# A fused attention and expert kernel: unchained front, three one-bank score buffers, and the split of the maxima on GpSimd

### Which function is being tuned?

```python
xn = layernorm(x)
xh = xn[:, :, :64]
x1 = layernorm(xh + mha(xh, ...))             # 8 heads of 8, softmax over 2048 keys
xsh = holt(xn)[:, :, :64]                     # level, trend: a linear recurrence over time
x2 = layernorm(xsh + mha(xsh, ...))
y  = concatenate([x1, x2]);  s = layernorm(y + feed_forward(y))

scores = softmax(xn @ wg.T)                   # 32 experts in 8 groups
# keep the 4 groups with the largest maximum, then the 4 best experts in them;
# pos = running count of an expert's tokens; a token beyond the capacity is dropped
x = x + s * silu(expert_layer(xn))
# second layer: selective scan, feed-forward, as in the first ... not touched
```

### What does the change do?

It does four things. The recurrence is written as matmuls with precomputed matrices: `hz` gives the states at the start of all 16 tiles at once, `hs` carries them into the levels, so there is no step from tile to tile; ScalarE copies the states once, and the levels in four pieces. The normalisation's last step moves from VectorE to ScalarE, and a copy of the transposed tokens to GpSimd; TensorE starts before all constants are loaded. The routing on VectorE is rewritten: group ranks by 7 short comparisons of neighbours, masks in bf16 that are kept for later, and the splits of queries and keys come after it. In the attention, the scores have three buffers of one bank and the exponentials 64 instructions a unit, of 512 columns each; the split of the maxima goes from VectorE to GpSimd, whose queue is unrolled. The scattered rows of the experts are cleared in the first 8 units, where it was in the first 16.

```diff
-EXPS, TURN, AHEAD = 44, 37, 10
+EXPS, TURN, AHEAD = 64, 54, 10
+SLOTS = EXPS + 1
-def exp_blocks():
-...
+def bank_of(u, e):
+
+    return (SLOTS * u + e + (e > TURN)) % 3
+
+TURN_BANK = [(SLOTS * u + TURN + 1) % 3 for u in range(UNITS)]
...
 # VectorE, front
+            def factors_x(j):
+                mean, std = (mvx[:, TB * j:TB * (j + 1), i:i + 1] for i in range(2))
+                v.wait_ge(std_ready, j + 1)
+                link(v.reciprocal(std, std))
+                v.scalar_tensor_tensor(mean, mean, -1.0, std, ALU.mult, ALU.mult).then_inc(nrm_ready, 1)
...
+            for d in range(1, NG):
+                first, second = slice(0, NG - d), slice(d, NG)
+                link(v.tensor_tensor(beaten[:, :, first], GM[:, :, first], GM[:, :, second], ALU.is_ge))
+                link(v.tensor_tensor(rank[:, :, second], rank[:, :, second], beaten[:, :, first], ALU.add))
+                link(v.tensor_tensor(rank[:, :, first], rank[:, :, first], beaten[:, :, first], ALU.subtract))
...
             for k in range(KTOP):
...
-                link(v.tensor_tensor(T1, M, wk, ALU.is_equal))
-                link(v.tensor_tensor(T1, T1, exps, ALU.mult))
-                if k > 0:
-                    split_block(2 * k - 1)
-                link(v.tensor_reduce(EK[:, :, k:k + 1], T1.unsqueeze(2), X_AX, ALU.min))
-                link(v.tensor_tensor(T2, exps, ek, ALU.is_equal))
-                link(v.tensor_tensor(SEL, SEL, T2, ALU.add))
-                link(v.scalar_tensor_tensor(T2.rearrange("p t e -> p (t e)"), T2.rearrange("p t e -> p (t e)"), -4.0, M.rearrange("p t e -> p (t e)"), ALU.mult, ALU.add))
-                link(v.tensor_copy(M, T2))
-                if k < KTOP - 1:
-                    split_block(2 * k)
-            v.sem_inc(sel_done, 1)
-            split_block(NB - 2)
+                link(v.tensor_tensor(hots[4], M, wk, ALU.is_equal))
+                link(v.tensor_tensor(hots[4], hots[4], exps, ALU.mult))
+                link(v.tensor_reduce(EK[:, :, k:k + 1], hots[4].unsqueeze(2), X_AX, ALU.min))
+                link(v.tensor_tensor(hots[k], exps, ek, ALU.is_equal))
+                link(v.scalar_tensor_tensor(flat(M), flat(hots[k]), -4.0, flat(M), ALU.mult, ALU.add))
+            v.tensor_scalar(SEL, M, -2.5, None, ALU.is_lt).then_inc(sel_done, 1)
...
-            split_block(NB - 1)
-
+            for j in range(NB):
+                split_block(j)
...
 # VectorE, attention
-            def unit_max(uu, slot, trip):
+            def unit_max(uu):
...
                 v.wait_ge(mx_done, CHUNKS * (uu + 1))
-                link(v.tensor_reduce(nmx[:, 0, :], mxp[:, :, :], X_AX, ALU.max, negate=True))
-                if uu > 0:
-                    v.wait_ge(mt_ready, uu)
-                link(v.tensor_copy(spl[:, 0, :], nmx[:, 0, :]))
-                link(v.tensor_tensor(nmx[:, 1, :], nmx[:, 0, :], spl[:, 0, :], ALU.subtract))
-                link(v.tensor_copy(spl[:, 1, :], nmx[:, 1, :]))
-                v.tensor_tensor(spl[:, 2, :], nmx[:, 1, :], spl[:, 1, :], ALU.subtract).then_inc(spl_ready, 1)
+                after(v, spl_ready, uu)
+                v.tensor_reduce(nmx[:, 0, :], mxp[:, :, :], X_AX, ALU.max, negate=True).then_inc(nmx_ready, 1)
+                v.wait_ge(nmx_ready, uu + 1)
...
 # ScalarE
+            def norm_x(j):
+                act.wait_ge(nrm_ready, j + 1)
+                for t in range(TB * j, TB * (j + 1)):
+                    ins = act.activation(S0[:, t, :], X[:, t, :], ACT.Identity, bias=mvx[:, t, 0:1], scale=mvx[:, t, 1:2])
+                ins.then_inc(xn_ready, 1)
...
+            def level_out(q):
+                act.wait_ge(h_level, q + 1)
+                for b in range(B):
+                    ins = act.activation(XC[DH:P, b * S + q * 512:b * S + (q + 1) * 512], PS[b * DH:(b + 1) * DH, LEVEL[q], :], ACT.Copy)
+                ins.then_inc(h_out, 1)
...
-                    act.activation(probs[:, at:at + n * 512], EXB[e % 2][:, 0:n, :].rearrange("p a c -> p (a c)"), ACT.Exp,
+                    act.activation(probs[:, at:at + 512], PS[:, bank_of(u, e), :], ACT.Exp,
                                    scale=float(1.0 / np.sqrt(np.float32(DK)))).then_inc(exp_done, 1)
...
 # GpSimd
+            for j in range(NB):
+                pool.wait_ge(xnT_out, j + 1)
+                pool.tensor_copy(XC[0:DH, j * 512:(j + 1) * 512], XNT[0:DH, j * 512:(j + 1) * 512]).then_inc(xc_ready, 1)
...
+            def largest(uu):
+                pool.wait_ge(nmx_ready, uu + 1)
+                after(pool, mt_ready, uu)
+                plink(pool.tensor_copy(spl[:, 0, :], nmx[:, 0, :]))
+                plink(pool.tensor_tensor(nmx[:, 1, :], nmx[:, 0, :], spl[:, 0, :], ALU.subtract))
+                plink(pool.tensor_copy(spl[:, 1, :], nmx[:, 1, :]))
+                pool.tensor_tensor(spl[:, 2, :], nmx[:, 1, :], spl[:, 1, :], ALU.subtract).then_inc(spl_ready, 1)
...
+            def scatter(u):
...
+                        if i == 1 and n == 1:
+                            largest(u - 2)
+                        pool.indirect_dma_start(xe_d, bass.IndirectOffsetOnAxis(rows_s[i][:, n:n + 1], 0), xn_s[i][:, :], None,
...
 # TensorE
+            def holt(q):
+                for t in range(TB * q, TB * (q + 1)):
+                    hx = XN_B[:, :, t, 0:DH]
+                    mm = pe.matmul(PS[0:2 * TCH, 7, 0:P], hz[:, 2 * TCH * t:2 * TCH * (t + 1)], hx, start=(t == 0), stop=(t == TCH - 1))
+                if q == TCH // TB - 1:
+                    mm.then_inc(h_state, 1)
+                for t in range(TB):
+                    for b in range(B):
+                        pe.matmul(PS[b * DH:(b + 1) * DH, LEVEL[q], t * P:(t + 1) * P], XN_B[:, b, TB * q + t, 0:DH], cst[:, 0:P], start=(t == 0), stop=False)
+
+            def carry(q):
+                pe.matmul(PS[:, LEVEL[q], :], hsb[:, :], hs[:, q * 512:(q + 1) * 512], start=False, stop=True).then_inc(h_level, 1)
...
-                for e, (first, blocks) in enumerate(EXP):
-                    after(pe, exp_done, EXPS * u + e - 1)
-                    if e == TURN + 2 and not final:
+                for e in range(EXPS):
+                    after(pe, exp_done, EXPS * u + e - 2 + (TURN < e <= TURN + 2))
+                    if e == TURN + 3 and not final:
                         pe.wait_ge(mt_out, u + 2)
...
                     if e == TURN and not final:
-                        turn_max(u + 1)
+                        pe.wait_ge(exp_done, EXPS * u + e - 1)
+                        turn_max(u + 1, TURN_BANK[u])
...
-                    if EXPS * wu + EXP_OF[4 * pair + 3] <= EXPS * u + e - 2:
+                    if EXPS * wu + 4 * pair + 3 <= EXPS * u + e - 3:
```

More of the change, by code:

```diff
@@ L116, in after @@
         eng.wait_ge(sem, count)
[L119 to L137, removed]
 def build(nc, a, out):
@@ L225, in build @@
         gt = [probs[:, i * 1024:(i + 1) * 1024].rearrange("p (t e) -> p t e", e=E) for i in range(6)]
-        gcmp = [stack_f[:, i * 2048:(i + 1) * 2048].rearrange("p (t g q) -> p t g q", g=NG, q=NG) for i in range(2)]
+        beaten, rank = (stack_f[:, i * NT * NG:(i + 1) * NT * NG].rearrange("p (t g) -> p t g", g=NG) for i in range(2))
+        hots = [probs[:, i:i + 512].bitcast(BF16).rearrange("p (t e) -> p t e", e=E) for i in (0, 512, 4096, 4608, 3072)]
         part_ = lambda i: stack_f[:, i * CAP:(i + 1) * CAP]
@@ L304, in build @@
         HF = [HH, SG]
-        hst = [sb(f"hst_{i}", [2, B, DH]) for i in range(2)]
-        dve_chain, act_chain = sem("dve_chain"), sem("act_chain")
+        hsb = sb("hsb", [2 * TCH, P])
+        dve_chain, pool_chain = sem("dve_chain"), sem("pool_chain")
         ch = Chain(nc.vector, dve_chain)
-        c_ld = sem("c_ld")
+        id_ld, c0_ld, c_ld = sem("id_ld"), sem("c0_ld"), sem("c_ld")
         ones_set = sem("ones_set")
@@ L374, in aff1 @@
             return affine[:, 4 + i, :].unsqueeze(1).broadcast_to([P, TB, P])
-        lg_ready, lg_out, sel_done, rows_done = (
-            sem(n) for n in ("lg_ready", "lg_out", "sel_done", "rows_done"))
+        lg_ready, sel_done, rows_done = (sem(n) for n in ("lg_ready", "sel_done", "rows_done"))
         ew_ld = [sem(f"ew_ld{i}") for i in range(4)]
@@ L393, in build @@
         MXB = [PS[:, 4:6, :], PS[:, 6:8, :]]
-        PT = PS[:, 1, :].bitcast(BF16)
-        EXB = [PS[:, 2:3, :], PS[:, 0:2, :]]
         OB = PS[:, 3, :]
         YB = [wa[2], wa[4]]
[L398 to L401, removed]
+        vp_ = VP.rearrange("p t c -> p (t c)")
+        hz, hs = vp_[:, 0:512], vp_[0:2 * TCH, 512:512 + S]
+        CONSTS0 = [(wgT[:, :], "wgT"), (cst[:, :], "consts"), (hz, "hz"), (hs, "hs")]
+        CONSTS = [(wsq[:, :, :], "wsq"), (bcol[:, :], "bcol"), (brow[:, :], "brow"), (ones1[:, :], "ones"),
+                  (onesq[:, :], "onesq"), (wff1[:, :], "wff1"), (wff2[:, :, :], "wff2")]
+        LEVEL = [4, 5, 6, 0]
         CONSTS1 = [(win[:, :], "win"), (wp[:, :], "wp"), (wo1[:, :], "wo1"),
@@ L437, in _ @@
             load_x(0)
```

(185 more changed lines are left out.)

132 lines of the change are left out of this document (55 added, 77 removed).

### What did one profiled run look like?

How to read it: one execution, slowest core, us unless ns; L and a number is a source line. 1 busy time by engine, 2 the same in 40 slices (tenths; PEclk the granted TensorE clock), 3 DMA queues, 4 the chain that set the end, 5 groups by cost and what they waited for, 6 DMA issues and landing times.

```text
span 2272.4 us, 33204 instructions
## 1 busy us (share of the span) xinstructions
PE 1890.1 (83%) x11838; PEld 713.1 (31%) x11838; DVE 1841.8 (81%) x2868; ACT 1429.3 (63%) x2168; POOL 301.2 (13%) x371
## 2 busy tenths in 40 slices
PE   5953888888888888888888888887998878689894
PEld 4320121221221222122212122222775544346563
DVE  7499999999999999999999999990434888568778
ACT  2220688778788778887887877888331344467542
POOL 2000000000000001421222222100004765000000
PEclk9965899999999999999999999999998889889896
DMA  2022011011111111111111111101775343232221
GB/s 69 15 99 90 16 56 37 32 57 36 34 56 34 35 56 43 55 43 36 40 43 33 41 42 33 45 9 35 210 201 147 101 127 93 76 89 58 91 75 38
DMA packets 145795, 143.41 MB, mean 63 GB/s; under 512 B 29542, under 2 KB 124778, under 8 KB 145514
## 3 DMA queue, kind: packets, MB, share of 16 engines
q1 hardware_dynamic: 137290, 124.14, 18.3%
q0 software_dynamic: 8352, 17.29, 2.5%
HBM read 80.57 MB, written 60.03 MB: 62 GB/s over the span
## 4 chain that ended last, share of the span: by engine, by line
PE 66%; DVE 15%; ACT 14%; issue 3%; DMA 1%; SPq 1%; ACTq 0%; DVEq 0%
PE PS L1586 22%; PE PS L1614 14%; ACT probs L1215 10%; PE PS L1568 7%; DVE mxp L774 5%; PE PS L1661 3%; PE PS L1717 2%; PE PS L1817 2%; PE PS L1835 1%; PE PS L1648 1%; PE PS L1726 1%; PE PS L1526 1%; ACT SG L1199 1%; PE PS L1527 1%; PE PS L1838 1%
## 5 line engine op out<-in xcount | busy, mean ns | idle before, releaser
L774 DVE TENSOR_REDUCE mxp<-PS 128x1 f32<-128x1024 f32 x1024 | 1203.0, 1220 | 108.8 <-PE PS L1568 103.5
L1215 ACT ACTIVATE probs<-PS 128x512 f32<-128x512 f32 (+1 forms) x1408 | 1041.4, 790 | 260.1 <-PE PS L1614 258.0
L1614 PE MATMUL PS<-stacks 51*128 51x512 bf16 x2048 | 539.2, 384 | 139.3 <-ACT probs L1215 135.7
L1568 PE MATMUL PS<-stacks 48*128 48x512 bf16 x2048 | 513.1, 390 | 80.7 <-DVE mxp L774 51.2
L1586 PE MATMUL PS<-probs,VH 128*32 128x512 f32 x4096 | 546.3, 605 | 2.6 <-ACT probs L1215 0.7
L1614 PEld LDWEIGHTS PS<-stacks 51*128 51x128 bf16 x2048 | 136.1, 93 | 798.4 <-ACT probs L1215 760.3
L1482 POOL DMA_INDIRECT VP<-oe_d,ROWI x128 | 133.8, 1046 | 328.9 <-DMA oe_d<-stacks 266.4
L1464 POOL DMA_INDIRECT xe_d<-xn_s,rows_s x128 | 124.8, 975 | 382.3 <-PE PS L1586 355.3
L1568 PEld LDWEIGHTS PS<-stacks 48*128 48x128 bf16 x2048 | 121.3, 94 | 149.4 <-DVE mxp L774 95.9
L1586 PEld LDWEIGHTS PS<-probs,VH 128*32 128x32 f32 x4096 | 81.5, 108 | 191.1 <-issue 152.7
L795 DVE TENSOR_TENSOR stacks<-stacks,PS 128x640 f32<-128x640 f32 x32 | 26.2, 820 | 130.4 <-ACT stacks L1247 130.4
(11 more groups left out here) (357 smaller groups left out, 1959.1 us busy)
## 6 DMA issues: line engine op xcount, KB each, us to landing
xe_d<-zt SPq DMA_DIRECT2D x16, 640.0 KB
stacks<-xe_d SPq DMA_DIRECT2D x32, 320.0 KB, 3.5
oe_d<-stacks SPq DMA_DIRECT2D x32, 320.0 KB, 2.8
o_d<-SG SPq DMA_DIRECT2D x256, 32.0 KB
ews<-in_ew_dram SPq DMA_DIRECT2D x33, 192.0 KB, 2.4
stacks<-ql_d SPq DMA_DIRECT2D x64, 96.0 KB
stacks<-kl_d SPq DMA_DIRECT2D x64, 96.0 KB
probs<-xs_d SPq DMA_DIRECT2D x18, 256.0 KB, 3.8
```

The lines of the kernel that those rows point to most:

```text
L774: v.tensor_reduce(mxp[:, n // 2, n % 2:n % 2 + 1], MXB[n % 2].rearrange("p a c -> p (a c)"), X_AX, ALU.max).then_inc(mx_done, 1)
L1215: act.activation(probs[:, at:at + n * 512], EXB[e % 2][:, 0:n, :].rearrange("p a c -> p (a c)"), ACT.Exp, scale=float(1.0 / np.sqrt(np.flo ...
L1568: mm = pe.matmul(MXB[n % 2][:, i, :], QS[w][o:o + MAXROWS, (n // 2) * P:(n // 2 + 1) * P], KS[w][o:o + MAXROWS, key:key + 512], start=True ...
L1614: mm = pe.matmul(EXB[e % 2][:, i, :], KS[w][o:o + KROWS + 3, kt * P:(kt + 1) * P], QS[w][o:o + KROWS + 3, q0:q0 + 512], start=True, stop=True)
```

### How long did it take before?

| | us |
|---|---|
| median of 3 runs | 2276.72 (2275.4 to 2277.05) |
| the profiled execution's own time | 2274.32 |
| its span in the profile | 2272.4 |
| TensorE busy | 1890.1 (83%) |
| VectorE busy | 1841.8 (81%) |
| ScalarE busy | 1429.3 (63%) |
| GpSimd busy | 301.2 (13%) |

### Did it help?

Faster: a run takes 5.9% less time than it did.

| | before | after |
|---|---|---|
| median, us (8 runs each) | 2276.88 (2275.06 to 2278.29) | 2141.68 (2138.66 to 2143.59) |
| span of the profiled execution, us | 2272.4 | 2136.4 |

The kernel after takes 0.9407 of the time before, with a 95% interval of 0.9397 to 0.9417: 135 us less. The two traces divide it. The first exponential starts at 189.00 us where it was 239.90, so the front gives 50.9 us. From there to the end of the last weighing it is 1258.6 us (to 1447.56) where it was 1343.0 (to 1582.91): the attention gives 84.4 us. What comes behind is 688.8 us long, and was 689.5.

What follows compares the result with a forecast made beforehand. The prediction took two stretches to decide: the front, where everything waits for VectorE, and the attention, 32 units long. It summed 2276.7 - 45 - 61 = 2171 us and predicted 2170 us, range 2125 to 2225.

Steps and rivals of the forecast that it cites:

- Both terms of the forecast: Whole kernel: 45 us off the front, where everything waits for VectorE, and 61 us off the 32 attention units.
- TensorE's wait for exponentials (4.1 us a unit) goes: Attention: three equal buffers let TensorE run one exponential further ahead, so most of 4.1 us a unit should go.
- All three engines then want 36.5 to 38 us a unit: Attention: TensorE, VectorE and ScalarE near balance; with some waits 40.1 us a unit, from 42.0, saving 61 us.
- ScalarE's neighbours overlap by some 0.05 us: Attention, ScalarE: 64 exponentials sum to 38.1 us; with overlap, two evacuations and a copy, some 36.5 us a unit.
- The small maxima operations leave VectorE but for one: Attention, VectorE: all but one of the small maxima operations leave this engine; no separate size given.
- The front gives 45 us: Front: wait of 31.07 us goes, less perhaps 5; routing some 20 us shorter, less 5; normalisation goes to ScalarE.
- later logits: Front: logits were expected to come later after the change, taking back perhaps 5 us of the removed wait.
- a shorter routing: Front, VectorE: fewer passes, copies and steps save some 20 us, of which short comparisons take back 5.
- The wait goes since the chain goes and the splits move behind the routing: Front: VectorE's 31.07 us wait at the first query split, behind the step-by-step recurrence, should go through both moves.
- The strongest way to slower: Attention: each of 64 hand-overs keeps ScalarE's 0.19 us idle; 48.7 us a unit, about 2445 us; slower 0.09.

### Why was the prediction right, and where its sizes were off?

The forecast was 2170 us (2125 to 2225), and the time is 2141.7. The main cause is the one forecast for the larger part: with three buffers of one bank TensorE keeps two exponentials ahead of ScalarE, and its wait for them falls from 38.9 to 2.3 us in 400. Where only that look-ahead was cut to one, with banks, sizes and all else as after the change, the kernel took 2413.5 us, 272 us more, and a unit of the attention 46.97 us instead of 39.26. No run has two exponentials ahead in the old sizes of one and two banks, so what the finer exponentials give beside the look-ahead is not shown. Both terms of the forecast were too small, the front by 6 us and the attention by 23.

1. *TensorE's wait for exponentials (4.1 us a unit) goes.* Right. It was 38.9 us in 400 us before and is 2.3 us after. The eight weighing matmuls hold TensorE for 1.06 us, as long as two exponentials; a second buffer ahead covers that, and one does not.

2. *All three engines then want 36.5 to 38 us a unit, and with some waits it is 40.1.* The mis-sized term. A unit takes 39.26 us where it took 42.10, and the attention as a whole gave 84.4 us instead of the 61 forecast. The waits put on top were too large: 2 us over the slowest engine, where it is 1.1 over TensorE's own 38.2 (388.77 of 400 us at 39.26 a unit). TensorE, put at 36.7 us, was taken too low: its score matmuls keep it busy for 0.302 us each (197.2 us for 653) where it was 0.264 (160.2 for 607). A likely reason, which no run isolates, is that two scores were sent together to a two-bank buffer, often in 0.39 us for both, and that each is released by itself now. TensorE sets the pace: with each maximum taken over half its scores, VectorE was busy for 53% of the time instead of 96%, and a unit still took 39.11 us.

3. *ScalarE's neighbours overlap by some 0.05 us, so 64 exponentials need no more than 36.5 us.* Right in kind, with the overlap put too small: four in a row take 2.06 to 2.07 us, where four of 603 ns would be 2.41, so each of the three joints saves 0.12 us. ScalarE is busy for 348.27 of 400 us, 34.2 a unit. The Trainium skill's page "ScalarE: Activation LUTs", section "What ACT_TABLE_LOAD costs", says that consecutive ACTIVATEs overlap by about 93 ns. The runs here lie on both sides of it: 0.12 us a joint in the kernel after, and 0.07 with one exponential ahead, where four of 595 ns take 2.16 us.

4. *The small maxima operations leave VectorE but for one.* The forecast gave it no price of its own. It is worth 22.9 us: with the split back on VectorE the kernel took 2164.5 us and a unit 39.96. It is paid through TensorE: at the end of a unit its next maxima matmul waited 0.90 us for VectorE, and 0.19 us with the split on GpSimd. The same move alone in the kernel before left a unit at 42.10 us, since TensorE waited for exponentials there; the whole kernel took 0.998 of its time. So 2.84 us a unit come in three steps: the split on GpSimd 0.00, finer exponentials with one ahead +4.87, the second one ahead -7.71. The order matters: with the split on VectorE the last two together take off 2.14 us.

5. *The front gives 45 us: 31 of the wait less 5 for later logits, 15 of a shorter routing, and the rest from the normalisation.* It gave 50.9 us by the traces, and the sum came near because its errors offset each other. The 31.07 us in which VectorE waited for the first queries are gone: the recurrence without its chain brings them out of PSUM at 50.25 instead of 103.96 us. The routing's parts are some 23 us shorter: each of four rounds takes 7.0 us where it took 9.5, the group ranks and the masking take about 7 us less, and the part behind the splits, which the forecast left out, 22.5 us where it took 28.3. The logits did not come later, but at 40.23 us where they had come at 40.61. So the normalisation's move to ScalarE and all else ahead of the logits gave this path 0.4 us together: VectorE waited 16.40 us before them instead of 6.74. And 3.0 us of new waits came in at later splits and behind them.

6. *The wait goes since the chain goes and the splits move behind the routing.* Either is nearly enough by itself, which the forecast did not separate. The splits moved alone, with the chain in place, took the kernel before to 2253.2 us, 22.4 us less, and brought the first maximum from 192.37 to 168.13 us. The chain removed, with the splits back between the steps of the rewritten routing, gave 2136.4 us, which is not to be told from the whole change.

7. *The strongest way to slower: each of the 64 hand-overs keeps its idle time, 48.7 us a unit and about 2445 us.* It did not come: ScalarE idles for 0.08 us per exponential (51.7 of 400 us, 64 a unit) instead of 0.19. But its price was nearly right for the kernel without the second buffer ahead: with one exponential ahead it was 46.97 us a unit and 2413 us, 6% slower than the kernel before.

### What carries over to other kernels?

Where an engine takes its queue in order and mixes long bursts with short producer steps, the number of buffers ahead has to cover the longest burst: here 1.06 us of weighing against exponentials of about half a microsecond each, so two ahead and not one. A short side task on a partner engine can cost nothing while another wait is the longer one, and most of its length once that wait is gone (here 0.00 and 0.70 us a unit for four operations of 0.175 us), so its price should be measured in the kernel in which the bottleneck has already moved. A wait that needs two things at once, a late producer and an early place in the consumer's queue, can go with either; here both together did not pay twice.

### What did the runs show of the hardware?

An exponential over 512 columns takes 596 ns and one over 1024 takes 1023 ns, so about 0.17 us of each is fixed by this difference (twice 596 less 1023); yet 64 small ones in place of 44 cost ScalarE little, since its neighbours overlap: 34.2 us busy a unit, against 33.6 before. On GpSimd the four operations of the split take 0.20 to 0.22 us each, where VectorE's took 0.175, and run beside VectorE's maxima; the maxima stayed at 1220 ns.
